# A row LSTM and a sigmoid scan on one core: who writes the kept columns of the last two rows, and what the third store waits for

## What was changed

Slices 5, 6 and 7 now lie in slots 3, 4 and 5 in order, so that one DMA copies a row's kept columns instead of two. For rows 62 and 63 there is no such copy: ScalarE writes these columns from PSUM straight to the slots (`keep`). The stores of these rows to the scratch count on a semaphore of their own, and the first sigmoid waits for the copies up to row 61 and for the two `keep`. The FFN product of row 62 is done half by half between the transposes of row 63, with its split into two float16 parts also in halves. GpSimd's third store no longer waits for the loads of all five slices.

```diff
--- before.py
+++ after.py
@@ -65,7 +65,7 @@
 
 def slot_of(ws):
 
-    return ws % RING + RING * (ws // FIRST_KEPT)
+    return ws % RING if ws < FIRST_KEPT else RING + ws - FIRST_KEPT
 
 
 class Row:
@@ -200,8 +200,9 @@
             sem(s) for s in ("ig", "fc", "c", "h", "hhi", "hlo", "x1"))
         ffn_done, ev_done, bn_done = sem("ffn"), sem("ev"), sem("bn_part")
         bn_step, bn_ready = sem("bn_step"), sem("bn_ready")
-        early_in, slice_in = sem("early_in"), sem("slice_in")
-        last_normed, last_back, last_hi, last_lo = (sem(s) for s in ("last_normed", "last_back", "last_hi", "last_lo"))
+        early_in, slice_in, late_out = sem("early_in"), sem("slice_in"), sem("late_out")
+        last_normed, last_back, last_hi, last_lo, kept_done = (
+            sem(s) for s in ("last_normed", "last_back", "last_hi", "last_lo", "kept_done"))
         slice_out = [sem(f"slice_out{ws}") for ws in range(SLICES)]
         vy_done, z_done, y_done = ([sem(f"{s}{q}") for q in range(Q)] for s in ("vy", "z", "y"))
         cmp_step, cmp_sum, flag_ready = sem("cmp_step"), sem("cmp_sum"), sem("flag_ready")
@@ -276,21 +277,19 @@
                     sp.wait_ge(stats_done[1], r.count(1))
                 sp.dma_start(xt, xt_d[bass.ds(r.count(1), 1), :, :].rearrange("r c n -> c (r n)")).then_inc(xt_in, 16)
 
-            def store_wx(r, half, at=stage):
+            def store_wx(r, half, at=stage, late=False):
                 sp.wait_ge(ev_done, r.count(2, half + 1))
                 src = at[half].rearrange("c (s n) -> c s n", n=SC)
-                first, row = half * SLICES // 2, r.count(1)
+                first, row, out = half * SLICES // 2, r.count(1), late_out if late else wx_out[half]
                 if half == 0:
                     sp.dma_start(halves_of_first(wx_d)[:, :, row, :],
-                                 src[:, 0, :].rearrange("c (a n) -> c a n", a=2)).then_inc(wx_out[0], 16)
+                                 src[:, 0, :].rearrange("c (a n) -> c a n", a=2)).then_inc(out, 16)
                 skip = 1 - half
-                sp.dma_start(one_row(wx_d, first + skip, first + SLICES // 2, row), src[:, skip:, :]).then_inc(wx_out[half], 16)
-                if half:
+                sp.dma_start(one_row(wx_d, first + skip, first + SLICES // 2, row), src[:, skip:, :]).then_inc(out, 16)
+                if half and not late:
                     kept = slices[:, :].rearrange("c (k h n) -> c k h n", k=2 * RING, h=H)
-                    for a, b in ((FIRST_KEPT, FIRST_KEPT + 1), (FIRST_KEPT + 1, SLICES)):
-                        s = slot_of(a)
-                        sp.dma_start(kept[:, s:s + b - a, bass.ds(r.count(1), 1), :].rearrange("c s r n -> c s (r n)"),
-                                     src[:, a - first:b - first, :]).then_inc(wx_out[half], 16)
+                    sp.dma_start(kept[:, RING:, bass.ds(r.count(1), 1), :].rearrange("c s r n -> c s (r n)"),
+                                 src[:, FIRST_KEPT - first:, :]).then_inc(wx_out[half], 16)
 
             def store_x1(r):
                 sp.wait_ge(x1_done, r.count(2, 2))
@@ -352,13 +351,14 @@
             sp.wait_ge(wx_out[0], 32 * (H - 3))
             load_slice(0, 0, H // 2, early_in)
             for half in range(2):
-                store_wx(row_before, half, late_stage[0])
+                store_wx(row_before, half, late_stage[0], late=True)
             load_slice(0, H // 2, H - 3, early_in)
             for half in range(2):
-                store_wx(last_row, half, late_stage[1])
-
-            sp.wait_ge(wx_out[0], 32 * H)
-            sp.wait_ge(wx_out[1], 48 * H)
+                store_wx(last_row, half, late_stage[1], late=True)
+
+            sp.wait_ge(wx_out[0], 32 * (H - 2))
+            sp.wait_ge(wx_out[1], 32 * (H - 2))
+            sp.wait_ge(late_out, 96)
             for p in range(2):
                 sp.wait_ge(x1_out[p], 48 * H // 2)
             sp.wait_ge(bn_done, 2 * H)
@@ -519,16 +519,15 @@
                     own = slice((4 * half + i) * C, (4 * half + i + 1) * C)
                     ins = nc.tensor.transpose(last_ps[half][:, i * C:(i + 1) * C], x1[last_row.p][:, own], ident)
                 ins.then_inc(tr_done, 1)
-            for half in range(2):
+            pe.wait_ge(ev_done, 2 * (H - 2))
+            for half, bank in enumerate((q_ps, gate_ps[3])):
+                pe.wait_ge(nlo_done[2], H - 1 + half)
+                ffn_product(bank, half, yn).then_inc(ffn_done, 1)
                 for i in range(4):
                     n = 4 * half + i
                     pe.wait_ge(last_normed, n + 1)
                     ins = nc.tensor.transpose(back_ps[half][:, i * C:(i + 1) * C], by_token[:, n * C:(n + 1) * C], ident)
                 ins.then_inc(last_back, 1)
-            pe.wait_ge(nlo_done[2], H - 1)
-            pe.wait_ge(ev_done, 2 * (H - 2))
-            for half, bank in enumerate((q_ps, gate_ps[3])):
-                ffn_product(bank, half, yn).then_inc(ffn_done, 1)
             for half, bank in enumerate((s_ps[1], q_ps)):
                 pe.wait_ge(last_lo, half + 1)
                 if half:
@@ -664,7 +663,7 @@
             def evacuate(r, half, t):
                 act.wait_ge(ffn_done, r.count(2, half + 1))
                 if t >= 1:
-                    act.wait_ge(wx_out[half], r.count(32 + 16 * half))
+                    act.wait_ge(wx_out[half], r.count(32))
                     act.wait_ge(bn_done, r.count(2, half - 1))
                 unscaled(stage[half], q_ps)
 
@@ -717,23 +716,34 @@
 
             act.wait_ge(normed_done[2], H - 1)
             act.wait_ge(ffn_done, 2 * (H - 2))
-            nc.scalar.copy(yn[0], normed[2]).then_inc(nhi_done[2], 1)
+            for half in range(2):
+                own = slice(half * N, (half + 1) * N)
+                nc.scalar.copy(yn[0][:, own], normed[2][:, own]).then_inc(nhi_done[2], 1)
+
+            def keep(row, bank):
+                kept = slices[:, RING * SLOT:].rearrange("c (k h n) -> c k h n", k=RING, h=H)[:, :, row, :]
+                first = (FIRST_KEPT - SLICES // 2) * SC
+                nc.scalar.activation(kept, bank[:, first:].rearrange("c (k n) -> c k n", n=SC), ACT.Copy,
+                                     scale=unscale[:, 4:5]).then_inc(kept_done, 1)
+
             for half in range(2):
                 act.wait_ge(last_back, half + 1)
                 nc.scalar.copy(last_yn[0][:, half * N:(half + 1) * N], back_ps[half][:, :]).then_inc(last_hi, 1)
             for half, bank in enumerate((q_ps, gate_ps[3])):
                 act.wait_ge(ffn_done, 2 * (H - 2) + half + 1)
                 unscaled(late_stage[0][half], bank)
+            keep(H - 2, gate_ps[3])
             for half, bank in enumerate((s_ps[1], q_ps)):
                 act.wait_ge(ffn_done, 2 * (H - 1) + half + 1)
                 unscaled(late_stage[1][half], bank)
+            keep(H - 1, q_ps)
 
 
             act.wait_ge(bn_ready, 1)
             for q in range(Q):
                 if q == 0:
-                    for half in range(2):
-                        act.wait_ge(wx_out[half], (32 + 16 * half) * H)
+                    act.wait_ge(wx_out[1], 32 * (H - 2))
+                    act.wait_ge(kept_done, 2)
                 nc.scalar.activation(by_row(warm_columns(warm_y[0], q)), warm_source(0, q), ACT.Sigmoid, bias=bn_b,
                                      scale=bn_s).then_inc(y_done[q], 1)
             for j in range(1, WARM):
@@ -816,11 +826,16 @@
             rows(pool, row)
 
 
+            def low_half(half):
+                own = slice(half * N, (half + 1) * N)
+                pool.wait_ge(nhi_done[2], H - 1 + half)
+                nc.gpsimd.tensor_tensor(yn[1][:, own], normed[2][:, own], yn[0][:, own], ALU.subtract).then_inc(nlo_done[2], 1)
+
             normalize(row_before, 2, x1[row_before.p])
+            low_half(0)
             pool.wait_ge(var_done[2], H)
             nc.gpsimd.tensor_tensor(token[0][:, 1, 0, :], var[0][:, 1, :], halves[:, 1, :], ALU.pow).then_inc(rs_done, 1)
-            pool.wait_ge(nhi_done[2], H - 1)
-            nc.gpsimd.tensor_tensor(yn[1], normed[2], yn[0], ALU.subtract).then_inc(nlo_done[2], 1)
+            low_half(1)
 
 
             pool.wait_ge(bn_step, 4)
@@ -840,8 +855,6 @@
             for ws in range(1, SLICES):
                 for q in range(Q):
                     pool.wait_ge(y_done[q], WARM + (ws + 1) * SW)
-                if ws == RING - 1:
-                    pool.wait_ge(slice_in, 16 * FIRST_KEPT)
                 s = slot_of(ws)
                 add_to_output(out_d[:, ws, :, :], slices[:, s * SLOT:(s + 1) * SLOT], slice_out[ws])
             for ws in range(SLICES):
```

## The computation

```python
# x: (16, 128, 64, 64) float32
x = x + conv_lstm(ln_c(x))            # over the 64 image rows: masked 1x3 convolution of the row,
                                      # 1x3 convolution of h, gates i, f, o, g; c = f*c + i*g; h = o*tanh(c)
t = to_tokens(x)                      # (16, 4096, 128)
Wx = einsum('bti,hi->bth', ln_t(t), W)
Wx = (Wx - mean) * rsqrt(var + 1e-5) * gamma + beta   # mean, var per channel over all 65,536 tokens
def step(yt, wx_t):                   # over the 4096 tokens, y0 = 0
    yt = sigmoid(wx_t + yt @ V.T)
    return yt, yt
x = from_tokens(t + ys)
```

## Baseline

| what | value |
|---|---|
| median of 3 runs | 1760.78 us |
| the profiled execution | 1760.16 us, its span 1758.4 us |
| TensorE busy | 1620.7 us (92%) |
| ScalarE busy | 1285.6 us (73%) |
| VectorE busy | 1227.9 us (70%) |
| granted clock of TensorE | 0.966 of full |
| stores of 4096 KB issued by GpSimd | 7, median 49.2 us from issue to landing |

### Profiler output for the unedited kernel

How to read it: one execution, slowest core, us unless ns; L and a number is a source line. 1 busy time by engine, 2 the same in 40 slices (tenths; PEclk the granted TensorE clock), 3 DMA queues, 4 the chain that set the end, 5 groups by cost and what they waited for, 6 DMA issues and landing times.

```text
span 1758.4 us, 37222 instructions
## 1 busy us (share of the span) xinstructions
PE 1620.7 (92%) x13831; PEld 1427.7 (81%) x13831; DVE 1227.9 (70%) x4026; ACT 1285.6 (73%) x2245; POOL 1295.7 (74%) x592
## 2 busy tenths in 40 slices
PE   3999999999999999999999999999999999597840
PEld 1888888888888888888888888888888888496830
DVE  6777777777777777777777777777777776596840
ACT  4777777777777777777777777777777777396840
POOL 6788888888888888888888888888888886300100
PEclk9999999999999999999999999999999999798875
DMA  5566666666666666666666666666666664689999
GB/s 179 167 226 226 210 208 209 224 222 205 203 214 226 226 209 208 211 223 221 202 210 211 226 226 209 207 211 225 220 204 206 215 202 155 229 237 278 193 208 197
DMA packets 336582, 373.02 MB, mean 212 GB/s; under 512 B 80784, under 2 KB 286096, under 8 KB 319376
## 3 DMA queue, kind: packets, MB, share of 16 engines
q1 hardware_dynamic: 318720, 335.63, 57.7%
q0 software_dynamic: 16528, 33.56, 10.5%
q10 hardware_dynamic: 1152, 1.45, 0.2%
HBM read 222.70 MB, written 135.30 MB: 204 GB/s over the span
## 4 chain that ended last, share of the span: by engine, by line
PE 83%; ACT 6%; DMA 3%; DVE 2%; issue 1%; POOL 1%; SPq 0%; ACTq 0%; POOLq 0%; DVEq 0%
PE gate_ps L451 56%; PE s_ps L429 19%; PE q_ps L471 5%; ACT slices L748 5%; PE p_ps L464 3%; DMA out<-slices 2%; ACT extra L743 1%; DMA slices<-wx_scratch 1%; PE gate_ps L540 0%; DVE slices L926 0%; DMA slices<-slices 0%; DMA slices<-xt 0%; ACT gate_ps L691 0%; SPq L292 0%; DVE slices L880 0%
## 5 line engine op out<-in xcount | busy, mean ns | idle before, releaser
L451 PE MATMUL gate_ps<-slices 128*128 128x256 f16 x9120 | 1112.5, 273 | 4.9 <-ACT gate_ps L680 4.9
L451 PEld LDWEIGHTS gate_ps<-slices 128*128 128x128 f16 x9120 | 894.0, 98 | 135.3 <-ACT gate_ps L680 6.2
L429 PE MATMUL s_ps<-slices 128*128 128x256 f16 x3048 | 418.9, 274 | 10.0 <-POOL slices L812 10.0
L691 ACT ACTIVATE gate_ps<-gate_ps,extra 128x512 f32<-128x512 f32 x384 | 287.5, 749 | 133.0 <-PE gate_ps L451 133.0
L780 POOL TENSOR_TENSOR slices<-slices 128x1024 f32<-128x1024 f32 x127 | 299.3, 2357 | 113.2 <-DMA slices<-stats_scratch 113.1
L429 PEld LDWEIGHTS s_ps<-slices 128*128 128x128 f16 x3048 | 299.5, 98 | 45.6 <-issue 10.0
L782 POOL TENSOR_TENSOR slices<-slices 128x1024 f32<-128x1024 f32 x127 | 299.8, 2361 | 10.0
L680 ACT COPY gate_ps<-s_ps 128x512 f32<-128x512 f32 x512 | 287.6, 562 | 0.1
L775 POOL TENSOR_TENSOR slices<-slices 128x16 f32<-128x16 f32 x66 | 191.4, 2900 | 103.3 <-DVE slices L938 103.3
L954 DVE TENSOR_TENSOR gate_ps<-gate_ps,extra 128x512 f32<-128x512 f32 x128 | 89.6, 700 | 154.0 <-ACT gate_ps L691 154.0
L949 DVE TENSOR_TENSOR extra<-gate_ps,extra 128x512 f32<-128x512 f32 x128 | 88.5, 692 | 122.8 <-ACT gate_ps L691 122.7
(11 more groups left out here) (125 smaller groups left out, 1957.6 us busy)
## 6 DMA issues: line engine op xcount, KB each, us to landing
slices<-stats_scratch SPq DMA_DIRECT2D x127, 1024.0 KB, 5.3
slices<-xt SPq DMA_DIRECT2D x64, 512.0 KB, 8.0
slices<-x SPq DMA_DIRECT2D x64, 512.0 KB, 3.8
x_scratch<-slices SPq DMA_DIRECT2D x64, 512.0 KB, 5.5
out<-slices SPq DMA_DIRECT2D x64, 448.0 KB, 4.6
out<-slices POOLq DMA_DIRECT2D x7, 4096.0 KB, 49.2
wx_scratch<-slices SPq DMA_DIRECT2D x64, 256.0 KB, 3.0
slices<-wx_scratch SPq DMA_DIRECT2D x4, 4096.0 KB, 12.2
```

The source lines that it names most:

```text
L429: last = nc.tensor.matmul(s_ps[k % 2][:, 0:HALF].rearrange("c (j b) -> c j b", b=GB), w, v, start=(n == 0), stop=(n == len(parts) - 1))
L451: last = nc.tensor.matmul(pairs(gate_ps[k][:, :], q), w, v, start=False, stop=(n == len(steps) - 1), skip_group_check=True)
L691: nc.scalar.activation(gate_ps[k][:, :], gate_ps[k][:, :], ACT.Sigmoid, bias=bias[:, b:b + 1], scale=unscale[:, b:b + 1]).then_inc(done, 1)
```

## A guess before measuring

The prediction took the warm-up scan, then the accumulating stores, to bound the kernel one after the other. Its terms, 7.6 us (earlier scan) and 4.3 us (third store), summed to 11.9 us, from 1760.8 to 1749 us, range 1745 to 1753.

## On the chip

The edit saved 0.9% of the run time.

The changed kernel takes 1745.03 us (median of 4 runs, 1744.09 to 1745.15) against 1760.82 us before (now the median of 4 runs): a ratio of 0.991, 95% interval 0.9897 to 0.9922. That is 15.8 us less; the sum had given 11.9. The profiled execution took 1744.09 us, its span is 1742.3 us.

A forecast was written before the change was run, and what follows sets the result against it.

The forecast's parts named there:

- the sum: Whole kernel: 7.6 us from the scan plus 4.3 us from the third store, 11.9 us, from 1760.8 to 1749 us.
- the earlier start of the scan: Warm-up scan: without the wait for the last row's copy, scan and first store start about 7.6 us earlier.
- the third store: Window 1630 to 1640, 116 GB/s instead of 205: queuing this store early wins back 4.3 us of store time.
- The two writes by ScalarE: Kept columns: some 0.55 us each, one where ScalarE waited for TensorE, one after the last evacuation during VectorE's statistics.
- The reordered FFN: FFN of row 62: moves the last evacuation by less than a microsecond.
- are paid either way: Fifth slice's load: its 12 us of transfer cost the same alone or beside a store; overlap wins or loses nothing.
- The rival that was named: Stores and load disturb each other, store rate falls a tenth over roughly 160 us: about 1765 us; chance of slower 0.03.

## Afterwards

### Why the prediction was right in its direction and too small

The prediction added two terms, 7.6 us for the earlier start of the scan and 4.3 us for the third store, and came to 11.9 us; the kernel became 15.8 us faster.

**The main cause.** The end of this kernel is set by the DMA queues. The stores that add to the output run at 208 GB/s to the end, until some 57 us after the last sigmoid of the scan, so each microsecond in which the queues carried nothing while stores were due (a hole) is a microsecond of the time. The change closes such holes in two ways, and each was measured alone. ScalarE writes the kept columns of the last two rows, on whose copy by DMA the scan had waited: without the free third store this part gave 8.7 us. And the third store no longer waits for the load of the fifth slice: taken out of the kernel before, this wait gave 8.2 us, put back into the changed one it cost 7.3.

Hole by hole: at the first store the kernel before lost 8.2 us at that rate and the changed one 1.8. The load of the fifth slice goes into the slot of the second, so it starts when the second store has landed; ahead of it the queues lost 2.3 us against none, behind it 5.4 us against 0.6. The loads ahead of the first store end 1 us earlier (the bytes stop at 1557 before, at 1556 after), which makes 6.4 + 1.0 + 2.3 + 4.8 = 14.5 us. Two small terms bring it to 15.9, against 15.8 measured: the load of the fifth slice itself costs 0.8 us less (below), and a dip of 0.6 us ahead of the second slice's store (1585 to 1588, 165 GB/s) is gone.

**The earlier start of the scan: right, and sized well.** The prediction gave it 7.6 us, from the end of the memset behind the normalisation's constants (1523.77 + 0.17) to the first sigmoid at 1531.57. With only the third store's wait put back, the changed kernel took 1752.30 us against 1760.97 before, 8.7 us for this part; with only that wait taken out of the kernel before, 7.8 us were left for it. The cause was right as well: with the columns copied by DMA again and all else kept, ScalarE waited 10.58 us for the copy and the time rose by 6.9 us to 1751.93. The two writes by ScalarE that take the copy's place lasted 0.59 and 0.62 us (forecast 0.55), the first between the evacuations, where the kernel before had left ScalarE idle for 0.59 us, the second beside VectorE's statistics, as forecast.

**The reordered FFN: right to be left out.** The prediction expected less than a microsecond of it. It moved the end of the last evacuation from 1521.24 to 1520.52. With the old order in the changed kernel the first sigmoid started 0.74 us later, and the time was 1744.91 us, the same. The likely reason is new, though: the load of the third slice keeps the queues busy until 1556, and the first store, issued at 1553.17 or 1.68 us later, reaches its rate at the same time (81 and 70 GB/s in 1556 to 1559).

**The third store: right in kind, the term too small.** This is the step that failed. The prediction counted one hole, behind the load of the fifth slice, as 4.3 us from the window 1630 to 1640. It held that this load is alone on the queues for all its 12 us, that these "are paid either way", and that nothing is won by the overlap itself. Put back into the changed kernel, the wait cost 7.3 us; taken out of the kernel before, it gave 8.2 us. Three things were missed:

- The hole behind the load began before the landing was seen. The bytes stop at 1629.0, the landing shows at 1630.35, the store is issued at 1630.91 and its bytes flow from 1633. The window began a microsecond too late: 5.4 us, not 4.3.
- Of the load's 12.09 us from issue to landing only 10 carry bytes. The other two, with the landing of the store ahead of it, were a second hole of 2.3 us (1616 to 1619) while the third slice lay ready in SBUF since about 1596. A store that is already queued fills it.
- Beside a queued store the load costs a little less. In the changed kernel 11 us at 416 GB/s moved 4.58 MB, of which 0.38 MB belong to the store, worth 1.85 us at 208 GB/s, so the load of 4.19 MB cost 9.2 us instead of 10. With only the wait taken out of the kernel before, the same working gives the same: 15 us (1619 to 1634) moved 5.39 MB, 1.20 MB of them the store's, worth 5.75 us, which leaves 9.25. When the changed kernel issued the store together with the load instead of ahead of it, the 11 us beside the load moved 1.9 us of store bytes less and the hole of 1.9 us ahead of it was back; the kernel took 1748.91 us, 3.9 more.

Together 5.4 - 0.6 + 2.3 + 0.8 = 7.9 us, between the two measurements.

By the Trainium skill (DMA: Bandwidth & Descriptors, section "Anatomy of one DMA — SWDGE (gpsimd) path") a DMA issued by GpSimd has a fixed cost of about 2.0 us, most of it the receipt of the last write before the semaphore moves. The trace agrees, though this load is issued by SyncE: 12.09 us from issue to landing for 10 us of bytes, 1.35 of the other two behind the last byte (1629.0 to 1630.35).

**The rival that was named did not come.** The prediction's way to a slower kernel was that stores and loads disturb each other and the stores' rate falls by a tenth, for about 1765 us. Once the load had landed, the stores ran at 208 GB/s in the changed kernel as before. The load of the fifth slice did become longer, 15.61 us instead of 12.09, and that cost nothing, as forecast.

### What to carry to other kernels

Where the DMA queues set the end, look for windows with few or no bytes in them, cut them where the bytes stop and start and not where a landing or an issue is seen, and price each by the rate of the transfer that is late. A wait that keeps a transfer back so that another has the queues to itself pays for two hand-offs: here 7 to 8 us for a load that it shortened by 3.5 us (15.61 to 12.12) and that was not the limit. A small copy on which compute waits belongs ahead of a large load on its queue, or, better here, is written by the engine that has the data in hand (with the third store's wait in place in both cases, 8.7 us with the FFN reordered as well, against 5.0 for moving the load). Once the start has met the next limit (here, it seems, the end of the loads), an earlier start brings little.

### What the runs showed of the hardware that was not expected

- The copy of the kept columns landed in 3.04 us with nothing large ahead of it, and in 6.17 and 8.12 us when it followed a load of 1.90 MB on the same queue, by 4.3 and 2.4 us (128 KB in the first two, 192 KB in the third). The Trainium skill (DMA: Bandwidth & Descriptors, section "Queues, rings and completion order") says that each DMA engine consumes a ring's descriptors in order; these three runs agree.
- From the issue of a store by GpSimd to its first bytes it is about 2 us (1630.91 to 1633 in the kernel before, and 1622.99 to 1625 in the changed kernel with the third store's wait put back), so in these runs a queue that had run dry stayed so for at least that long after the issue.
- The plain loads moved 4.19 MB in 10 us (419 GB/s), the stores that add to the output move the same in 20.2 us (208 GB/s). Both show a DMA share of 1.0 or more: busy engines alone do not tell how much is being moved.
- The first columns of the scan vary with TensorE's clock. The first sigmoid starts at 1523.27 in the changed kernel and at 1523.42 in the one that issues the third store together with the load, which differs only later. The granted clock in 1525 to 1530 was 0.76 and 0.52 (full is 2.4 GHz, half 1.2), after 5 us in which TensorE had been busy for 1.13 and 0.98 us, and the first stores came at 1553.17 and 1554.43. That microsecond moved with the clock, not with the change.
